# Scores of the last batch on two pairs of PSUM banks, filling products removed, half of a weight split moved to the second stage

**Profiler page.** How to read it: one execution, slowest core, us unless ns; L and a number is a source line. 1 busy time by engine, 2 the same in 40 slices (tenths; PEclk the granted TensorE clock), 3 DMA queues, 4 the chain that set the end, 5 groups by cost and what they waited for, 6 DMA issues and landing times. The chain is left out here.

```text
span 760.8 us, 13813 instructions
## 1 busy us (share of the span) xinstructions
PE 678.2 (89%) x5264; PEld 500.3 (66%) x5264; DVE 559.3 (74%) x817; ACT 411.0 (54%) x578; POOL 316.3 (42%) x314
## 2 busy tenths in 40 slices
PE   7676888999999999979889987979999999999993
PEld 5453554656566665645554466869898888989883
DVE  5596756667786787777644653777989898898976
ACT  5641466576766777675666615542635445453522
POOL 3485478577867777621324310022140404042230
PEclk9898699999999999999889998989999999999998
DMA  3036446346465546552105112100202020110101
GB/s 121 28 89 172 122 125 159 109 135 181 133 171 147 161 142 161 144 146 72 56 4 215 35 56 83 56 2 28 83 1 83 0 83 28 55 55 0 56 1 55
DMA packets 48814, 67.60 MB, mean 89 GB/s; under 512 B 6456, under 2 KB 27448, under 8 KB 48760
## 3 DMA queue, kind: packets, MB, share of 16 engines
q1 hardware_dynamic: 47860, 65.23, 29.2%
q10 hardware_dynamic: 900, 1.64, 0.8%
HBM read 43.12 MB, written 23.07 MB: 87 GB/s over the span
## 5 line engine op out<-in xcount | busy, mean ns | idle before, releaser
L744 DVE TENSOR_REDUCE bmax<-mx_ps 128x8 f32<-128x1024 f32 (+1 forms) x148 | 180.7, 1221 | 85.3 <-PE mx_ps L981 84.4
L639 ACT ACTIVATE prob<-ex_ps 128x1024 f32<-128x1024 f32 x160 | 164.0, 1025 | 82.5 <-PE ex_ps L1011 79.0
L484 POOL TENSOR_SCALAR_AFFINE_SELECT prob<-prob 128x512 f32<-128x512 f32 x128 | 88.4, 704 | 123.9 <-ACT prob L639 123.9
L1237 POOL TENSOR_TENSOR hm_l<-v_sb,hm_h 128x2048 fp32r<-128x2048 f32 x8 | 37.9, 4741 | 212.0 <-ACT hm_h L1291 212.0
L1514 PE MATMUL u_ps<-x1h,w_up_parts 128*128 128x512 f32 x256 | 91.3, 397 | 4.1 <-DVE v_sb L1363 4.1
L1514 PE MATMUL g_ps<-x1h,w_gate_parts 128*128 128x512 f32 x256 | 92.3, 402 | 1.4 <-DVE x1l L1354 1.4
L1277 ACT ACTIVATE qk_raw<-g_ps 128x512 f32<-128x512 f32 x64 | 37.8, 593 | 94.4 <-PE g_ps L1514 94.1
L1028 PE MATMUL pv_ps<-prob,v_sb 128*32 128x512 f32 (+3 forms) x1024 | 85.8, 455 | 0.0
L966 PE MATMUL mx_ps<-mask_b,half_id 64*128 64x128 bf16 x592 | 46.4, 236 | 35.1 <-DVE bmax L744 32.4
L966 PEld LDWEIGHTS mx_ps<-mask_b,half_id 64*128 64x128 bf16 x592 | 17.0, 95 | 91.2 <-DVE bmax L744 79.4
L1558 PE MATMUL d_ps<-wd_h,hm_h 128*128 128x256 f32 x224 | 63.4, 283 | 0.7 <-DVE hm_l L1431 0.4
(11 more groups left out here) (188 smaller groups left out, 1607.5 us busy)
## 6 DMA issues: line engine op xcount, KB each, us to landing
y_sb<-x SPq DMA_DIRECT2D x12, 512.0 KB, 4.0
xT_sb<-xT SPq DMA_DIRECT2D x8, 512.0 KB, 4.1
q_st<-q_parts SPq DMA_DIRECT2D x32, 128.0 KB, 2.7
k_st<-k_parts SPq DMA_DIRECT2D x32, 128.0 KB, 2.8
x<-y_sb SPq DMA_DIRECT2D x8, 512.0 KB, 3.3
xh<-x SPq DMA_DIRECT2D x8, 512.0 KB, 3.9
q_parts<-qk_rot SPq DMA_DIRECT2D x14, 256.0 KB, 3.1
k_parts<-qk_rot SPq DMA_DIRECT2D x14, 256.0 KB, 2.8
```

Of the source, the lines that this page charges most:

```text
L484: nc.gpsimd.affine_select(out=block, in_=block, compare_op=ALU.is_ge, fill=0.0, base=0, pattern=[[0, n], [1, P]], channel_multiplier=-1).t ...
L639: nc.scalar.activation(out, ex_ps[:], ACT.Exp).then_inc(ex_act, 1)
L744: nc.vector.tensor_reduce(out=out, in_=src, axis=AX.X, op=ALU.max).then_inc(mx_read, 1)
L1237: nc.gpsimd.tensor_tensor(hm_l[par][:, 0:4, :], h[0][:], hm_h[par][:, 0:4, :].bitcast(f32), ALU.subtract).then_inc(hm_ls[0], 1)
```

**Timings so far.**

| | before |
|---|---|
| median of three runs | 768.62 us (766.51 to 774.0) |
| profiled execution, its span | 762.9 us, 760.8 us |
| TensorE matmul / weight load busy | 678.2 us (89%) / 500.3 us |
| VectorE, ScalarE, GpSimd busy | 559.3, 411.0, 316.3 us |
| mean granted TensorE clock | 0.957 |
| last batch's score steps | about 396.7 to 435.4 us of the span |
| second stage's first instruction | 459.96 us |

**Task.**

```
x = x + attention(x)        # x: (8, 512, 256) f32; 16 heads of 16, rotary q and k, causal softmax, Wo
x = layernorm(x)
h = silu(x @ w_gate) * (x @ w_up)      # 256 -> 1024
h = keep the 2 largest magnitudes of every 4 neighbours of h
x = layernorm(x + h @ w_down)          # 1024 -> 256
```

**Patch.** Four things are changed. In the last batch, odd score steps go to the `mx_ps` banks and even ones to `ex_ps`, and step n waits for exponential n-2 instead of n-1. The two filling products a slot are gone (the 24 at the end of the stage stay). Of the eight pieces of the gate and up split, the four for the first half of the hidden columns stay in slots 145 to 148; the other four are done by VectorE at the start of the second stage, ahead of its first product, and TensorE waits for them ahead of the first and fifth projection. GpSimd's four small operations of the layer norm stand one slot later, behind the mask of a group's fifth step.

```diff
-LN_AT = [47, 48]
+LN_POOL_AT, LN_AT = 44, [47, 48]
-WARM_FROM, WARM, WARM_END, WARM_UP = SLOTS * (B - 1), 2, 24, 40
+WARM_END, WARM_UP = 24, 40
...
+    def split_weight(self, nc, dve, a, n):
+        pair, raw, c = (self.gate, self.up)[n // 2], self.raw_weights()[n // 2], n % 2
+        high, low = [pair[:, part, c, 4 * a:4 * a + 4, :] for part in range(2)]
+        part = raw.rearrange("p c (a q j) -> p c a j q", a=HALVES, j=4)[:, c, a]
+        nc.vector.tensor_copy(high, part).then_inc(self.w_parts, 1)
+        dve.wait_ge(self.w_parts, 2 * (4 * a + n) + 1)
+        nc.vector.tensor_tensor(low, part, high.bitcast(f32), ALU.subtract).then_inc(self.w_parts, 1)
...
+        def step_banks(b, n):
+            return mx_ps if b == B - 1 and n % 2 else ex_ps
...
-                if (b := batch_at(g, 43)) is not None:
+                if (b := batch_at(g, LN_POOL_AT)) is not None:
                     layer_norm(b)
...
-                nc.scalar.activation(out, ex_ps[:], ACT.Exp).then_inc(ex_act, 1)
+                nc.scalar.activation(out, step_banks(b, n)[:], ACT.Exp).then_inc(ex_act, 1)
...
-                if 0 <= g - SLOTS * (B - 1) - 5 < 8:
-                    split_ffn_weight(g - SLOTS * (B - 1) - 5)
+                if 0 <= g - SLOTS * (B - 1) - 5 < 4:
+                    split_first_weight(g - SLOTS * (B - 1) - 5)
...
-                if STEPS * b + n:
+                if b == B - 1 and n == 1:
+                    pe.wait_ge(mx_read, FILLS * B)
+                elif b == B - 1 and n > 1:
+                    pe.wait_ge(ex_act, STEPS * b + n - 1)
+                elif STEPS * b + n:
                     pe.wait_ge(ex_act, STEPS * b + n)
...
-                        last = nc.tensor.matmul(ex_ps[:, hp, at:at + S - P * kt],
+                        last = nc.tensor.matmul(step_banks(b, n)[:, hp, at:at + S - P * kt],
...
-                if WARM_FROM <= g < SLOTS * B:
-                    stay_warm(WARM)
             stay_warm(WARM_END)
...
+            for n in range(4):
+                shared.split_weight(nc, dve, 1, n)
             iteration(-1, 1, Dn=False)
...
+                if isinstance(b, int) and b == 0 and k in (0, 4):
+                    pe.wait_ge(shared.w_parts, 8 + 2 * k)
```

More of the change, by code:

```diff
@@ L802, in mean_and_variance, with split_first_weight @@
                     nc.vector.bn_aggr(meanvar[:, t, :], stats[:, t, :]).then_inc(mv, 1)
[L804 to L812, removed]
+            def split_first_weight(n):
                 if n == 0:
@@ L815, in split_ffn_weight @@
                     dve.wait_ge(ex_done, STEPS * (B - 1))
-                nc.vector.tensor_copy(high, raw).then_inc(shared.w_parts, 1)
-                dve.wait_ge(shared.w_parts, 2 * n + 1)
-                nc.vector.tensor_tensor(low, raw, high.bitcast(f32), ALU.subtract).then_inc(shared.w_parts, 1)
+                shared.split_weight(nc, dve, 0, n)
             for op, b, i in PROLOGUE:
@@ L1047, in stay_warm @@
             def stay_warm(n):
-                pe.wait_ge(mx_read, FILLS * B)
+                pe.wait_ge(ex_act, STEPS * B)
                 for _ in range(n):
```

**Estimate beforehand.** The prediction saw scores and exponentials alternating on one bank pair, then VectorE's order limiting the gain: 7 us saved, less 2.5 us for the clock and 1 us in the second stage, 3.5 us; 765.0 us, range 759.5 to 769.5 us.

**Outcome.** The kernel now needs 0.55% less time.

The changed kernel takes 764.9 us (median of 20 runs, 760.08 to 771.06) where the kernel before takes 768.61 us (763.8 to 774.0): the ratio is 0.9945, with a 95% interval of 0.9922 to 0.9969. It is faster, by about 4 us.

A forecast was written before the change was run, and what follows sets the result against it.

The forecast's parts named there:

- The 2.5 us that the prediction read: Last batch before the change: neighbouring exponentials start 2.5 us apart, though one takes 1.03 us.
- That part of the saving would be eaten by VectorE's order: Last batch: VectorE's wait for weights until 412.13 us, then in-order work to 419.91 us, delays the twelfth slot's transposes.
- not for 7 us: Twelfth slot of the last batch: TensorE stands from about 413 to 420 us, awaiting VectorE's last head work.
- the 1.3 us estimated: Last batch with two pairs of score banks: 1.3 us a slot, against steps of about 2.0 us before.
- no engine is full in the last batch: Last batch before the change: one pair of score banks makes scores and exponential alternate, so no engine is full.
- The clock charge: Last batch: without fillers and with the idle stretch, TensorE's clock falls for some microseconds, charged with 2.5 us.
- The case that the prediction feared: Stall through tail: lower clock doubles about 10 us of TensorE work, ending near 773 us; no separate chance given.
- The tail as a fixed chain: Behind the output product: norm, store, load and residual, ended by a DMA at 451.87 us, only shift.
- The cost in the second stage, up to 1 us: Second stage's start: four VectorE pieces of about 1.7 us last until 472.3 us; third projection waits up to 1 us.
- Norm behind the mask: GpSimd's norm one slot later: worth nothing visible, since the product with v stood behind other work.
- 7 less 2.5 us: Last batch: output product ends at about 431.6 instead of near 438.6 us, 7 us less; lower clock costs 2.5 us.

**Why the prediction was right, and which terms were off.**

The prediction was 765.0 us, a gain of 3.5 us; the measured median is 764.9 us against 768.61 us before, ratio 0.9945. That the two agree to 0.1 us is in part luck, as the terms below show. "The stretch" is the time from the last batch's first exponential to the second stage's first transpose, in one profile of each kernel: 62.78 us before, 57.13 us after. The fillers are products whose result is not used, two in each slot of the last batch.

**The main cause is the second pair of score banks in the last batch.** With one pair, the next scores wait for the whole exponential, and the exponential then waits for the scores: neighbours start 1.6 us apart at best (402.26 and 403.88 us in the kernel before). (The 2.5 us that the prediction read is the distance across the evacuation of the products with v, the mean was 2.01 us.) With two, exponentials inside a group start 0.9 us apart, and the twenty steps take 32.85 us from first to last exponential instead of 38.22 us. With the scores put back on one pair and all else left as changed, the steps took 37.22 us, the stretch 63.56 us and the kernel 769.1 us, ratio 1.0002 (0.9963 to 1.0042) to the kernel before: no gain is seen any more. The second pair did not do it all alone, though. With both pairs and two fillers a slot put back ahead of the next score step, the stretch was 59.88 us. So in these profiles about half of the 5.65 us came with the second pair, and the other half only when the fillers were gone as well; without the second pair their removal brought nothing. The Trainium skill (PSUM — Partial Sum Buffer, Summary: rules for kernel authors) says to aim products at a different bank while another is being read; the runs agree: the twenty steps took 32.85 us on two pairs and 37.22 us on one, all else equal, which is 4.4 us.

**That part of the saving would be eaten by VectorE's order was right, by another amount.** The prediction held that head work behind three weight pieces, behind a DMA, sets when the twelfth slot's transposes start, at 22.7 us after the batch's first exponential (419.91 - 397.22). It was 22.2 us (427.30 - 405.12). But TensorE stood there for 2.84 us, not for 7 us: it came late itself, since the first twelve slots ran at 1.6 us each (424.51 - 405.12 over 12) and not at the 1.3 us estimated. Ahead of step 12 ScalarE was full: two pieces of the norm, 1.08 us each, stand between its exponentials, and it was busy for 6.64 of 6.65 us. TensorE's waits of 0.65 and 1.39 us there are waits for ScalarE, and then the clock fell. That no engine is full in the last batch, as the prediction said of the kernel before, does not hold for the changed one there. The seven slots after it ran at 1.33 us (430.01 to 437.97 over 6). With the weight pieces moved behind the head work (VectorE's work on the attention heads of the batch before), the wait was gone, the stretch fell from 57.13 to 52.70 us, and the kernel took 759.84 us, ratio 0.9884. So another 4.43 us, nearly as much as was gained, had been left standing in VectorE's order. The intervals of the two whole-time ratios overlap a little (0.9922 to 0.9969, 0.9820 to 0.9949); the stretch, with the wait gone from the trace, shows the cause.

**The clock charge was near in size, but its cause was half wrong.** The prediction charged 2.5 us to missing fillers and to the idle time ahead of the twelfth slot's transposes. The granted clock was 0.57 in the ten microseconds from 420 us, and the work from the transposes at the twelfth slot to the next products with v took about 2.05 us longer than at the upper level (1.94 for 1.06, 0.80 for 0.50, 1.93 for 1.06 us). But it had fallen ahead of that idle time: within the products with v that begin at 421.19 us, after two score steps of 0.50 us each with waits of 0.65 and 1.39 us before them. With two fillers a slot put back and both pairs of banks kept, it stayed at 1.00 in the same place (TensorE waited only 0.32 us for VectorE there), and the stretch was 59.88 us, 2.75 us longer than without. So fillers in that place hold the clock and are not worth it. The case that the prediction feared, a lower clock all through the tail, did not come: the tail's mean clock was 0.93 before and after. The Trainium skill (TensorE: Matmul & The Clock Gate, What's actually happening) says that the gate follows how busy the array has been of late; the trace agrees, 1.00 with the fillers and 0.57 without.

**The tail as a fixed chain was right.** The prediction took what follows the output product (norm, store, load, residual) as only shifted. From the last exponential to the second stage's first transpose: 24.56 us before, 24.28 us after, 24.31 us with the pieces late. With one pair and no fillers, where the output product at its head ran in part at the lower clock, it took 26.34 us.

**The cost in the second stage, up to 1 us, was too high.** This was the charge for the four weight pieces that VectorE now does there. The stage's start, from its first transpose to GpSimd's first subtraction, is 0.7 us longer after than before (32.86 to 33.56 us), which looks like that charge. But with all eight pieces back in the first stage it was 33.87 us. What goes with the longer start is the clock: the stage's first transposes take 0.63 us in the profile with 32.86 us and 0.93 to 1.09 us in those with 33.56 us and more. In the kernel with fillers, which has the pieces there, they took 0.63 us and the start 32.94 us. So at the same clock the pieces cost about 0.1 us in these profiles.

**Norm behind the mask: nothing to be seen, as predicted.** Between the maxima of the third and fourth batch, at full clock, lie 44.57 us before (163.72 to 208.29) and 44.59 us after (165.85 to 210.44). No run changed this alone; the kernel with one pair of banks has the later norm and shows no gain.

In sum: the prediction had 7 less 2.5 us, 4.5 us, for the stretch, and 1 us of loss in the second stage. The stretch gained 5.65 us (62.78 to 57.13 us), which is 7.7 us less about 2.05 us of the lower clock, and the second stage lost nothing to be seen. The ratio of the whole times gives 4.2 us, with an interval of 2.4 to 6.0 us that holds both the forecast and the 5.65 us. The wrong pace of the first twelve slots did not show in the time, as VectorE's head work set the start of the twelfth slot's transposes either way, and the whole times scatter over more than 10 us. So the agreement of the medians is closer than the terms were.

**What to carry to other kernels.**

When one buffer makes two engines take turns, a second one helps only as far as the next thing in program order lets it: look along each in-order engine for work that waits for a slow arrival and stands ahead of what another engine will now want sooner. Moving such work a few slots down was worth 4.4 us of the stretch here, the second buffer with what went beside it 5.65 us. Where fillers keep a clock up, ask again what they cost once the waits that they filled are gone. And where whole times scatter by several microseconds, measure a small change by distances between events inside one trace, and do not judge it by two spans.

**What the runs showed of the hardware that was not expected.**

- The clock fell after waits of only 0.65 and 1.39 us between score steps of 0.50 us, well ahead of the wait of 2.84 us that I had blamed in the run with late weight pieces; those two waits were for a ScalarE that was full. It fell at about the same place in all three other runs without fillers (granted clock 0.66, 0.83 and 0.75 in the windows from 15 us after the first exponential), and not in the two kernels with them (1.00).
- Two fillers a slot kept it at 1.00 but filled TensorE to 15.00 of 15.00 us.
- The clock also dips at different times in the same code. The maxima of the last batch were complete at 392.85 us in the changed kernel and at 384.94 us with one pair of banks, whose program is the same up to there (386.87 us before). This scatter of 8 us is larger than the effect that was to be measured.
